# First attention of a fused two-layer block: projections ten units earlier, spread buffers in head, batch, token order

## Chip, cores and metric

The kernel runs on one core of one Trainium2 chip. The metric is the device time of one execution in microseconds (us). Before the change the median of three runs is 821.05 us (819.96 to 821.84).

## What is computed

`x` is 16 sequences of 128 tokens with 128 features, `ctx` has the same shape. Everything is float32.

```python
x = x + xattn0(layernorm(x), ctx)   # 16 heads of 8, biases on q, k, v and out
x = x + ffn0(layernorm(x))          # shared expert + 8 experts of 512, gelu, top-2 gates
x = x + xattn1(layernorm(x), ctx)   # 16 heads of 64
x = x + ffn1(layernorm(x))          # 8 experts of 352, silu(x W1) * (x W2), top-2
```

The change is in `xattn0`: `q = layernorm(x) @ Wq.T + bq`, `k = ctx @ Wk.T + bk`, `v = ctx @ Wv.T + bv`, a softmax over the 128 keys of each sequence and head, times `v`, and `@ Wo.T + bo`.

## The kernel before

**Groups, blocks, units.** The 2048 tokens are worked in NG = 4 groups of 512 tokens (BPG = 4 sequences). A group has QUADS = 4 blocks, one for each four heads, and a block has four units, one for each sequence. So there are NU = 64 units n = 0 to 63, UNITS = 16 in a group. One loop over n is written out for each engine, and every semaphore wait stands in program order in its engine's queue.

**A unit.** TensorE: `score(n+6)` (line 1005, queries x keys, only for the row maxima), `score_turned(n)` (lines 1021 and 1022: keys x queries with the maxima taken off), `weigh(n-1)` (line 1034, times v). VectorE: `row_max(n+6)` (line 1170), and once a block `shift` (line 1178), which spreads the maxima of the next block after `turn_max` (line 1012) has turned them. ScalarE: `exps(n)` (line 1108). At the end of a block come `copy_heads` (1119), `turn_heads` (1042) and `divide` (1192, 1195). Once a group come `values` (997), `turn_out` (1050) and `project_out` (1056).

**Keys and queries through memory.** Four heads of width 8 share one 128 x 128 matmul. For this one operand is "dense", the other is "apart": a buffer of 2048 columns in which the rows of head j (32 partitions) are non-zero only in head j's columns. A group's k and q are projected (`project`, line 990, into bank 6), rounded by ScalarE (`high`, line 1102) and completed by VectorE (`low`, line 1160), then stored by SyncE's queue in six DMAs (`store`, line 1267) into the DRAM tensor `stack`. From there each block is loaded twice, by `load_plain` for `score` and by `load_turned` for `score_turned`: one DMA for the dense operand (line 1278) and four for the spread one (line 1282) each. All of it is on SyncE's queue (SP): first the prologue's loads, then `store(0)`, two plain loads and one turned load, then for each block k: `store` if block k+2 begins a group, `load_plain(k+2)`, `load_turned(k+1)`. A load waits until the buffer's last reader is through, and for both stores of its group.

```python
if (k + 2) % QUADS == 0:
    store((k + 2) // QUADS)
load_plain(k + 2)
```

**Where a group's projections stand.** `project(g+1, k)` and `project(g+1, q)` are at u = 3 and u = 5 of group g's 16 units. The norm of the group ahead of them (`norm_stats`, `norm_power` on GpSimd, `norm_scale` on line 316, `norm_turn` on line 329, `norm_copy` on line 335) is at u = 0 to 4. Bank 6 holds in turn `turn_max`, the projections and the norm's transposes, each waiting for the read before it. Block 4(g+1), the first of group g+1, is first scored at n = 16g + 10.

**Prologue.** GpSimd sets constants, scales wq, takes `norm_power(0, 0)`, and clears `pick`, `shift`, the two key buffers (`wkq_hi`, `wkq_lo`), the two query buffers (`apart_q`) and parts of `v` (lines 2018 to 2021). VectorE's order is stats, `norm_scale(0, 0)`, `bq_scaled` (line 2035), for which ScalarE's first `high` waits. SP issues 28 loads and then four DMAs that zero the unused rows of `stack` (line 1975).

**After it.** `split_context` (lines 347 and 349) rounds the context for the second attention into `halves`, on VectorE at n = 13, 28, 45 and 51. Then the first expert layer runs; its expert 1 needs the gates (line 1569), and `head_weights` (lines 1442, 1450, 1452) stand in its steps j = 14 to 29.

Of the kernel before, what the change touches and what calls it, by code (L numbers as in the profile page):

```python
# [100 lines left out]
def row(t):  # L101
# [7 lines left out]
NORMS = [(2 * l + p, g) for l in range(2)  # L109
         for p, g in ((0, 0), (0, 1), (0, 2), (1, 0), (0, 3), (1, 1), (1, 2), (1, 3))]  # L110
# [4 lines left out]
CONTEXT_STEPS = [13, 28, 45, 51]  # L115
# [9 lines left out]
def norm_at(l, n, stage):  # L125

    g, u = divmod(n, UNITS)
    at = []
    if g < NG - 1 and OWN_STEPS[l].get(stage) == u:
        at.append((2 * l, g + 1))  # L130
    if 0 < g < NG and NEXT_STEPS[l].get(stage) == u:
        at.append((2 * l + 1, g - 1))
    return at
# [56 lines left out]
def build(nc, a, out):  # L190
# [6 lines left out]
    with ExitStack() as ctx:  # L197
# [721 lines left out]
        class FirstAttention:  # L919


            def __init__(self, stack):
# [10 lines left out]
                self.dense = {w: [b_(f"dense_{w}{i}_", [128, GROUP], F32R) for i in range(2)] for w in "kq"}  # L933
                self.apart = {"k": [wkq_hi, wkq_lo], "q": [b_(f"apart_q{i}_", [128, BPG * 512], F32R) for i in range(2)]}
# [11 lines left out]
                self.scaled, self.chosen = s("scaled"), s("chosen")  # L946
# [33 lines left out]
        def first_tensor(pe, A):  # L980
# [19 lines left out]
            def score(n):  # L1000
# [4 lines left out]
                pe.matmul(bank[n % 2][:, :], A.dense["q"][block % 2][:, tile(b)],  # L1005
                          A.apart["k"][block % 2][:, b * 512:(b + 1) * 512], start=True, stop=True).then_inc(A.scored, 1)
# [7 lines left out]
            def score_turned(n):  # L1014
# [4 lines left out]
                pe.wait_ge(A.turned_in[block % 2], 80 * (block // 2 + 1))  # L1019
                until(pe, A.exped, n - 1)  # L1020
                pe.matmul(ps[:, :], A.pick[:, tile(b)], A.shift[block % 2][:, :], start=True, stop=False)
                pe.matmul(ps[:, :], A.dense["k"][block % 2][:, tile(b)],  # L1022
                          A.apart["q"][block % 2][:, b * 512:(b + 1) * 512], start=False, stop=True).then_inc(A.turned, 1)
# [39 lines left out]
            pe.wait_ge(A.w_loaded, 16 * A.n_loads)  # L1063
            values(0)
            pe.wait_ge(A.chosen, 1)
            for n in range(A.ahead):
                score(n)
            turn_max(0)
            for n in range(NU + 3):
                if n + A.ahead < NU:  # L1070
                    score(n + A.ahead)
                if n < NU:
                    score_turned(n)
                if n % BPG == 2 and n // BPG + 1 < NU // BPG:
# [22 lines left out]
        def first_scalar(act, A):  # L1097
# [22 lines left out]

            act.wait_ge(bias_scaled, 1)
# [3 lines left out]
            for n in range(NU + 2):  # L1125
                if n < NU:
                    exps(n)
# [10 lines left out]
        def first_pool(p, A):  # L1138

            for n in range(NU):  # L1140
                if n == 4:
# [12 lines left out]
        def first_vector(v, A):  # L1154
# [72 lines left out]
            add_values(0)  # L1227
            for n in range(A.ahead):
                row_max(n)
            shift(0)  # L1230
            for n in range(NU + 4):
                if n + A.ahead < NU:
                    row_max(n + A.ahead)
                if n % BPG == 3 and n // BPG + 1 < NU // BPG:
# [9 lines left out]
                if n in CONTEXT_STEPS:  # L1244
                    split_context(v, CONTEXT_STEPS.index(n))
# [8 lines left out]
        def first_sync(sp, A):  # L1254

            def store(g):

                for job in range(2):
                    sp.wait_ge(bank6.read, bank6.done(("qk", 0, g, job)))
                    parts = (A.high[job], A.low[job], A.high[job]) if job == 0 else (A.high[job], A.high[job], A.low[job])  # L1260
                    if g >= 2 and job == 0:
                        last = QUADS * (g - 1) - 1
                        for buf in range(2):
                            sp.wait_ge(A.plain_in[buf], 80 * ((last - (last - buf) % 2) // 2 + 1))
# [836 lines left out]
```

## Time and profile before

| | |
|---|---|
| median of three runs | 821.05 us |
| the profiled execution | 820.39 us |
| its span in the trace | 818.6 us |
| TensorE busy | 677.5 us (83%) |
| VectorE busy | 539.8 us (66%) |
| ScalarE busy | 480.6 us (59%) |
| GpSimd busy | 288.8 us (35%) |
| mean granted TensorE clock | 0.946 |

The span counts from the first instruction to the last. The page divides it into 40 slices of 20.5 us, with a digit for the busy tenths of each engine in each. The first attention covers the first nine of them, up to about 190 us. A row of the timeline gives start, duration, engine, line, operation, out<-in and count, and in brackets how long the engine had been idle before and what ended that.

### The profile page before, as it was taken

The numbers are of one execution on the slowest core, as the hardware profiler recorded it, in microseconds if no ns is written. First come the engines' busy times: TensorE is split into PE (matmuls) and PEld (weight loads), VectorE is DVE, ScalarE is ACT, GpSimd is POOL, SyncE is SP. The second block draws the span as 40 slices with busy tenths as digits, with TensorE's granted clock in tenths as the row PEclk, the third lists the DMA queues.
The fourth block names the chain that finished last, engine by engine and source line by source line (L and its number), as shares of the span: only waits on it lengthen the run. The fifth ranks groups of instructions, "written<-read, shape, count | busy, mean of one in ns | idle before, by whom it ended". The sixth has DMA issues, their size and how long they took to land.

```text
span 818.6 us, 14481 instructions
## 1 busy us (share of the span) xinstructions
PE 677.5 (83%) x4254; PEld 516.8 (63%) x4254; DVE 539.8 (66%) x1309; ACT 480.6 (59%) x1263; POOL 288.8 (35%) x271
## 2 busy tenths in 40 slices
PE   1387777797886999999998999989999986869980
PEld 0244444455665777778686767757777766869980
DVE  5265565674756888877887775786686664747663
ACT  1033333346663888898787776666586642647762
POOL 6020202100202333331401585678646341625451
PEclk9999889899996999999999999999999997979995
DMA  5655454536999222201200033134000016769934
GB/s 158 212 165 166 122 171 133 144 100 87 226 144 230 78 77 77 77 31 46 106 0 1 2 128 120 60 106 157 31 33 28 2 24 223 283 218 336 339 145 154
DMA packets 69332, 101.06 MB, mean 123 GB/s; under 512 B 8556, under 2 KB 51952, under 8 KB 64400
## 3 DMA queue, kind: packets, MB, share of 16 engines
q1 hardware_dynamic: 50112, 87.34, 32.5%
q10 hardware_dynamic: 16656, 8.65, 8.1%
q0 software_dynamic: 2496, 4.24, 1.5%
q8 instruction: 33, 0.54, 0.3%
q14 instruction: 35, 0.29, 0.1%
HBM read 69.95 MB, written 31.16 MB: 124 GB/s over the span
## 4 chain that ended last, share of the span: by engine, by line
PE 53%; DVE 18%; DMA 11%; issue 9%; SPq 4%; ACT 3%; POOL 1%; DVEq 0%; POOLq 0%; ACTq 0%
PE bank L637 8%; PE bank L639 7%; PE bank L638 7%; PE bank L687 4%; DMA y<-slots 4%; PE bank L728 3%; PE bank L1484 3%; DVE hl__x L1547 3%; PE bank L1485 2%; PE bank L1486 2%; PE bank L710 2%; DVE xn L316 2%; DMA gate__x<-gate_rows 2%; PE bank L1005 1%; PE bank L1034 1%
## 5 line engine op out<-in xcount | busy, mean ns | idle before, releaser
L1547 DVE TENSOR_TENSOR hl__x<-h__x,hh__x 128x512 fp32r<-128x512 f32 x144 | 116.2, 823 | 39.7 <-ACT hh__x L1536 37.9
L1534 ACT ACTIVATE h__x<-bank,b 128x512 f32<-128x512 f32 x144 | 99.4, 690 | 51.3 <-PE bank L639 31.2
L1536 ACT ACTIVATE hh__x<-bank,b 128x512 fp32r<-128x512 f32 x144 | 98.2, 682 | 0.0
L1108 ACT ACTIVATE pt<-bank 128x512 f32<-128x512 f32 x64 | 38.3, 598 | 101.7 <-PE bank L1022 101.7
L311 POOL TENSOR_TENSOR rstd<-veps,minus_half 128x4 f32<-128x4 f32 x16 | 17.2, 1075 | 219.3 <-DVE veps L305 219.3
L783 ACT ACTIVATE p<-bank,negmax 128x128 f32<-128x128 f32 x256 | 90.4, 373 | 5.7 <-DVE negmax L837 5.7
L814 POOL TENSOR_TENSOR p<-p,rtotal 128x512 f32<-128x512 f32 x64 | 66.6, 1045 | 63.8 <-DVE rtotal L844 63.7
L1170 DVE TENSOR_REDUCE negmax_b<-bank 128x4 f32<-128x512 f32 x64 | 43.4, 687 | 55.1 <-PE bank L1005 55.0
L659 ACT ACTIVATE k_hi<-bank 128x512 fp32r<-128x512 f32 x64 | 38.2, 599 | 65.3 <-PE bank L639 63.8
L837 DVE TENSOR_REDUCE negmax<-bank 128x4 f32<-128x512 f32 x64 | 44.0, 688 | 44.1 <-PE bank L639 43.4
L1409 POOL TENSOR_TENSOR w_both<-w_raw,zeros 128x512 fp32r<-128x512 f32 x18 | 26.2, 1456 | 128.5 <-PE bank L1486 93.9
L1484 PE MATMUL bank<-hh__x,w_both 128*128 128x512 f32 x144 | 58.1, 404 | 9.8 <-DVE hl__x L1547 8.2
L1724 POOL DMA_INDIRECT picked<-out__s,goal x46 | 45.4, 987 | 51.2 <-DVE goal L1855 42.9
L637 PE MATMUL bank<-halves,w_both 128*128 128x512 f32 x144 | 58.4, 406 | 0.0
L1486 PE MATMUL bank<-hh__x,w_both 128*128 128x512 f32 x144 | 57.5, 399 | 0.0
L1485 PE MATMUL bank<-hl__x,w_both 128*128 128x512 f32 x144 | 57.5, 399 | 0.0
L639 PE MATMUL bank<-halves,w_both 128*128 128x512 f32 x144 | 57.0, 396 | 0.0
L638 PE MATMUL bank<-halves,w_both 128*128 128x512 f32 x144 | 57.0, 396 | 0.0
L783 ACT ACTIVATION_READ_ACCUMULATOR p<-bank,negmax 128x1 f32 x256 | 54.6, 213 | 0.0
L666 DVE TENSOR_TENSOR k_lo<-bank,k_hi 128x512 fp32r<-128x512 f32 x64 | 43.4, 678 | 16.3 <-ACT k_hi L659 15.2
L1862 DVE TENSOR_TENSOR h__s<-bank,act__s 128x256 f32<-128x256 f32 (+1 forms) x69 | 29.2, 423 | 25.6 <-ACT act__s L1801 24.3
L728 PE MATMUL bank<-pt,v 128*64 128x128 f32 x512 | 43.1, 292 | 0.0
(229 smaller groups left out, 1887.7 us busy)
## 6 DMA issues: line engine op xcount, KB each, us to landing
halves<-w_split SPq DMA_DIRECT2D x13, 1088.0 KB, 7.6
w_both<-w_split SPq DMA_DIRECT2D x10, 1088.0 KB, 8.0
w_split<-w_both SPq DMA_DIRECT2D x8, 1088.0 KB, 4.9
slots<-blank ACTq DMA_DIRECT2D x1, 8450.0 KB, 72.3
gate__x<-gate_rows SPq DMA_DIRECT2D x7, 1024.0 KB, 4.6
w_raw<-in_w SPq DMA_DIRECT2D x9, 512.0 KB, 4.0
dense_q<-stack SPq DMA_DIRECT2D x16, 256.0 KB, 2.9
dense_k<-stack SPq DMA_DIRECT2D x16, 256.0 KB, 2.7
```

The source lines that it names most:

```text
L637: pe.matmul(ps, w_lo, m_hi, start=True, stop=False)
L638: pe.matmul(ps, w_hi, m_lo, start=False, stop=False)
L639: return pe.matmul(ps, w_hi, m_hi, start=False, stop=True)
L728: ins = pe.matmul(ps[64 * half:64 * half + 64, col:col + 128], A.v[block % 2][:, at:at + 64], pt[:, tile(j)], start=True, stop=True)
L783: ins = act.activation(A.p[n % SLOTS][:, tile(j)], bank[n % 2][:, tile(j)], ACT.Exp, bias=negmax[:, col:col + 1], scale=1.0, accum_out=tot ...
L814: p.tensor_tensor(pr, pr, rtotal[:, s:s + 4].rearrange("p (h o) -> p h o", o=1).to_broadcast([128, 4, 128]), ALU.mult).then_inc(A.normed, 1)
L1484: pe.matmul(ps[:, :], lo, hh, start=(hb == 0), stop=False)
L1485: pe.matmul(ps[:, :], hi, hl, start=False, stop=False)
L1486: pe.matmul(ps[:, :], hi, hh, start=False, stop=(hb == X.nb - 1)).then_inc(X.h_used, 1)
L1534: act.activation(X.h[r][:, :], bank[r][:, :], ACT.Gelu, bias=bias).then_inc(X.acted, 1)
L1536: act.activation(X.h_hi[r][:, :], bank[r][:, :], ACT.Gelu, bias=bias).then_inc(X.hi_done, 1)
L1547: v.tensor_tensor(X.h_lo[r][:, :], X.h[r][:, :], X.h_hi[r][:, :].bitcast(F32), ALU.subtract).then_inc(X.lo_done, 1)
```

## The change

- `LEAD = 10`: the loops over n begin at -10. The projections, the own norm of a group (stats to bias) and with them the stores are placed by n + 10 in place of n. Group 1's stand in the prologue, `score` for n = 0 to 5 and `values(0)` too.
- The spread buffers are ordered head, batch, token. A load writes runs of 512 tokens where it wrote runs of 128; the matmul reads four runs of 128 columns where it read 512 in a row.
- `load_turned` loads two blocks with its five DMAs, into buffers twice as wide. One of these is the half of `halves` in which the split context was.
- ScalarE clears the spread buffers (`zeroed`), GpSimd's other clears go ahead of the scaling of wq. `bq_scaled` goes ahead of `norm_scale`.
- SP's prologue is in another order: the zero rows early, groups 2 and 3 of x and context and expert 0's weights after `load_plain(1)`; a store comes after the plain load of its step.
- `split_context` goes to steps j = 17, 21, 25, 29 of the expert layer.

```diff
+NORMS = [(p, g) for p in range(2) for g in range(NG)]
+CONTEXT_STEPS = [17, 21, 25, 29]
+LEAD = 10
...
+    own, step = divmod(n + LEAD, UNITS) if l == 0 else (g, u)
+    if own < NG - 1 and OWN_STEPS[l].get(stage) == step:
+        at.append((2 * l, own + 1))
...
+                self.dense_k = [b_(f"dense_k{i}_", [128, 2 * GROUP], F32R) for i in range(2)]
+                self.apart_k = [wkq_hi, wkq_lo]
+                self.apart_q = [halves[:, 2 * TOK:4 * TOK], b_("apart_q", [128, 2 * 4 * GROUP], F32R)]
...
             def projections(self, n):
-                g, u = divmod(n, UNITS)
+                g, u = divmod(n + LEAD, UNITS)
...
+                keys = A.apart_k[block % 2][:, :].rearrange("p (j b s) -> p j b s", j=4, b=BPG)[:, :, b, :]
...
+            for n in range(-LEAD, NU + 3):
+                if n + LEAD == 5:
+                    pe.wait_ge(A.w_loaded, 16 * A.n_loads)
+                    pe.wait_ge(A.chosen, 1)
+                if 0 <= n + A.ahead < NU:
                     score(n + A.ahead)
...
+            clear(A.apart_k[0])
+            clear(A.apart_q[0])
             act.wait_ge(bias_scaled, 1)
             high(0, 0)
             norm_copy(act, 0, 0)
             high(0, 1)
+            clear(A.apart_k[1])
+            clear(A.apart_q[1])
...
+            def load_turned(pair):
+                g, half = divmod(pair, 2)
+                if pair >= 2:
+                    sp.wait_ge(A.turned, 8 * (pair - 1))
+                landed, quads = A.turned_in[pair % 2], slice(2 * half, 2 * half + 2)
+                sp.dma_start(A.dense_k[pair % 2][:, :].rearrange("p (c t) -> p c t", c=2).bitcast(F32), stacked(g, 0, quads)
+                             ).then_inc(landed, 16)
+                spread(A.apart_q[pair % 2], stacked(g, 1, quads), landed)
...
+            for job in range(2):
+                store(0, job)
             sp.wait_ge(A.zero_rows, 64)
+            sp.wait_ge(A.zeroed, 1)
             load_plain(0)
+            sp.wait_ge(A.zeroed, 2)
             load_turned(0)
+            sp.wait_ge(A.zeroed, 3)
             load_plain(1)
+            for g in range(2, NG):
+                load_x(g)
+                load_ct(g)
+            load_weights(sp, X0, 0)
+            for job in range(2):
+                store(1, job)
+            sp.wait_ge(A.zeroed, 4)
             for k in range(blocks):
                 if k + 2 < blocks:
                     load_plain(k + 2)
+                if k % QUADS == QUADS - 1 and k + 1 < blocks - QUADS:
+                    for job in range(2):
+                        store(k // QUADS + 2, job)
+                if k % 2 and k + 1 < blocks:
+                    load_turned((k + 1) // 2)
...
+                    if zero and j in CONTEXT_STEPS:
+                        v.wait_ge(A0.turned, NU)
+                        split_context(v, CONTEXT_STEPS.index(j))
...
             norm_stats(v, 0, 0)
-            norm_scale(v, 0, 0)
             v.wait_ge(A0.kq_loaded, 64)
             v.tensor_scalar(A0.bq_scaled[:, :], A0.bias["q"][:, :], SCALE0, None, ALU.mult).then_inc(bias_scaled, 1)
+            norm_scale(v, 0, 0)
```

## Rows read from the trace of the kernel before

**Rows 1.** The page: TensorE's granted clock in 40 slices, in tenths.

```profile
PEclk9999889899996999999999999999999997979995
```

**Rows 2.** Waits of 0 to 170 us: total, times, longest, in us.

```profile
ACT k_hi L1102 <- DVE bq_scaled L2035: 7.4, 1, 7.4
```

**Rows 3.** Timeline of the start, 0 to 50 us.

```profile
7.06 9.93 DVE L316 TENSOR_SCALAR xn<-x,meanvar,rstd 128x128 f32<-128x128 f32 x4 [1.85 <-POOL rstd L311]
15.38 2.88 SPq L1975 DMA_DIRECT2D stack<-zeros  x4
24.05 0.52 SPq L1267 DMA_DIRECT2D stack<-k_hi  x1
27.20 0.74 SPq L1267 DMA_DIRECT2D stack<-q_lo  x1
30.98 0.34 SPq L1278 DMA_DIRECT2D dense_q<-stack  x1
36.02 1.19 PE L1005 MATMUL bank<-wkq_hi,dense_q 128*128 128x512 f32 x2 [11.80 <-DMA wkq_hi<-stack]
43.86 0.60 ACT L1108 ACTIVATE pt<-bank 128x512 f32<-128x512 f32 x1 [20.62 <-PE bank L1022]
47.06 1.11 DVE L316 TENSOR_SCALAR xn<-x,meanvar,rstd 128x128 f32<-128x128 f32 x4
47.12 0.60 ACT L1108 ACTIVATE pt<-bank 128x512 f32<-128x512 f32 x1 [1.38 <-PE bank L1022]
49.40 1.12 PE L990 MATMUL bank<-ct,wk 128*128 128x512 f32 x2 [0.61 <-DVE shift L1178]
52.09 0.66 PE L329 MATMUL bank<-ident,xn 128*128 128x128 f32 x4 [1.56 <-DVE k_lo L1160]
```

**Rows 4.** Timeline: the first scores of groups 1 and 3.

```profile
67.09 0.70 PE L1005 MATMUL bank<-wkq_hi,dense_q 128*128 128x512 f32 x1 [4.19 <-DMA wkq_hi<-stack]
...
150.29 0.79 PE L1005 MATMUL bank<-wkq_hi,dense_q 128*128 128x512 f32 x1 [4.44 <-DMA wkq_hi<-stack]
```

**Rows 5.** Timeline: `exps` of units 15, 16, 19, 20, with work between 19 and 20.

```profile
78.11 0.60 ACT L1108 ACTIVATE pt<-bank 128x512 f32<-128x512 f32 x1 [1.14 <-PE bank L1022]
79.75 0.60 ACT L1108 ACTIVATE pt<-bank 128x512 f32<-128x512 f32 x1 [1.04 <-PE bank L1022]
82.55 3.15 DVE L316 TENSOR_SCALAR xn<-x,meanvar,rstd 128x128 f32<-128x128 f32 x4
84.00 0.60 ACT L1108 ACTIVATE pt<-bank 128x512 f32<-128x512 f32 x1 [1.16 <-PE bank L1022]
92.32 0.60 ACT L1108 ACTIVATE pt<-bank 128x512 f32<-128x512 f32 x1 [3.27 <-PE bank L1022]
```

**Rows 6.** Timeline: a `values`, then `exps` of units 32, 48 and 63.

```profile
73.23 1.16 PE L997 MATMUL bank<-wv,ct 128*128 128x128 f32 x8
...
122.61 0.60 ACT L1108 ACTIVATE pt<-bank 128x512 f32<-128x512 f32 x1 [1.05 <-PE bank L1022]
164.82 0.60 ACT L1108 ACTIVATE pt<-bank 128x512 f32<-128x512 f32 x1 [1.97 <-PE bank L1022]
187.62 0.60 ACT L1108 ACTIVATE pt<-bank 128x512 f32<-128x512 f32 x1 [0.81 <-PE bank L1022]
```

**Rows 7.** DMA issues of 0 to 170 us: count, KB each, us to landing.

```profile
stack<-q_hi SPq DMA_DIRECT2D x8, 256.0 KB, 3.7
```

**Rows 8.** Windows: busy PE, PEld, DVE, ACT, POOL (count), clock, DMA share, GB/s.

```profile
20.00:36.00 16.00, 3.76 (x10) 2.47 (x11) 1.92 (x5) 1.01 (x2) 0.00 (x0) 1.00 0.73 232
```

**Rows 9.** Timeline: a context split, and the wait for the gates.

```profile
75.86 0.42 DVE L347 CAST halves<-ct 128x512 fp32r<-128x512 f32 x1
76.31 0.69 DVE L349 TENSOR_TENSOR halves<-ct,halves 128x512 fp32r<-128x512 f32 x1
...
251.89 1.22 PE L1442 MATMUL bank<-aw_raw_q_x,aw_raw_k_x 64*128 64x128 f32 x4 [9.25 <-DVE wkq_lo L1452]
253.00 1.60 POOL L1409 TENSOR_TENSOR w_both<-w_raw,zeros 128x512 fp32r<-128x512 f32 x1 [34.63 <-DMA w_raw<-in_w]
```

More of the change, by code:

```diff
@@ L1004, in score @@
                 until(pe, A.maxed, n - 1)
-                pe.matmul(bank[n % 2][:, :], A.dense["q"][block % 2][:, tile(b)],
-                          A.apart["k"][block % 2][:, b * 512:(b + 1) * 512], start=True, stop=True).then_inc(A.scored, 1)
+                keys = A.apart_k[block % 2][:, :].rearrange("p (j b s) -> p j b s", j=4, b=BPG)[:, :, b, :]
+                pe.matmul(bank[n % 2][:, :], A.dense_q[block % 2][:, tile(b)], keys, start=True, stop=True).then_inc(A.scored, 1)
             def turn_max(block):
@@ L1062, in first_tensor @@
             project(0, 1)
[L1063 to L1070, printed above, removed]
+            for n in range(-LEAD, NU + 3):
[3 more added lines that the diff above has]
+                if 0 <= n + A.ahead < NU:
                     score(n + A.ahead)
-                if n < NU:
+                if 0 <= n < NU:
                     score_turned(n)
-                if n % BPG == 2 and n // BPG + 1 < NU // BPG:
+                if n % BPG == 2 and 0 <= n // BPG + 1 < NU // BPG:
                     turn_max(n // BPG + 1)
@@ L1138, in first_pool @@
         def first_pool(p, A):
-            for n in range(NU):
-                if n == 4:
+            for n in range(-LEAD, NU):
+                if n == -5:
                     p.wait_ge(late_in, 16 * N_LATE)
@@ L1226, in first_vector @@
             v.wait_ge(A.w_loaded, 16 * A.n_loads)
[L1227 to L1232, printed above, removed]
+            for n in range(-LEAD, NU + 4):
+                if 0 <= n + A.ahead < NU:
                     row_max(n + A.ahead)
-                if n % BPG == 3 and n // BPG + 1 < NU // BPG:
+                if n % BPG == 3 and 0 <= n // BPG + 1 < NU // BPG:
                     shift(n // BPG + 1)
@@ L1252, in first_vector, with first_sync, spread, stacked @@
             add_out(NG - 1)
[L1254 to L1264, printed above, removed]
-                            sp.wait_ge(A.turned_in[buf], 80 * ((last - (last - buf) % 2) // 2 + 1))
-                    for i, part in enumerate(parts):
-                        sp.dma_start(stack[g % 2].rearrange("(a r) c -> a r c", r=32)[:, HD0 * i:HD0 * (i + 1),
-                                                                                   job * GROUP:(job + 1) * GROUP],
-                                     part[:, :].bitcast(F32)).then_inc(A.stored[job], 16)
-            def load(block, plain, whole, landed):
+        def first_sync(sp, A, load_x, load_ct):
+            def spread(wide, rows, landed):
+                for j in range(4):
+                    r = slice(32 * j, 32 * j + 32)
+                    to = wide[r, :].rearrange("p (j c t) -> p j c t", j=4, t=GROUP)[:, j, :, :].bitcast(F32)
+                    sp.dma_start(to, rows[r, :, :]).then_inc(landed, 16)
+            def stacked(g, job, quads):
+                return stack[g % 2].rearrange("(c p) t -> p c t", c=QUADS)[:, quads, job * GROUP:(job + 1) * GROUP]
+            def load_plain(block):
@@ L1279, in load @@
-                wide = A.apart[whole][block % 2][:, :].rearrange("p (b j s) -> p b j s", b=BPG, j=4).bitcast(F32)
-                for j in range(4):
-                    r = slice(32 * j, 32 * j + 32)
-                    sp.dma_start(wide[r, :, j, :], rows[r, col(whole)].rearrange("r (b s) -> r b s", b=BPG)
-                                 ).then_inc(landed[block % 2], 16)
-            def load_plain(block):
-                if block >= 2:
-                    sp.wait_ge(A.scored, 4 * (block - 1))
-                load(block, "q", "k", A.plain_in)
```

90 lines of the change are left out of this document (46 added, 44 removed).

## The prediction

> **What bounds the kernel now.** I read the page's slices first. The granted clock is at its full level (2.4 GHz) nearly everywhere, and dips in slices that belong to the first attention, up to 190 us, and once at the gates [rows 1]. The clock falls where TensorE has been idle, so the first attention is where it is kept waiting. Then the list of waits and the timeline, for what it waits for there. There are four kinds of place.
>
> The start: the first `exps` begins at 43.86. The queries' last store is issued at 27.20, because SP is busy with 28 loads and four zero-row DMAs until 18.26, these land, and only then does the first store start, at 24.05. The stores have landed at 30.98, the first score is at 36.02 [rows 3]. GpSimd's clears run beside `norm_scale`, which takes 9.93 us [rows 3], and `bq_scaled` stands behind it: ScalarE waits 7.4 us for that [rows 2].
>
> The group starts: the first score of groups 1 and 3 finds its keys 4.19 and 4.44 us late, that of group 2 in between [rows 4]. `project` at u = 3 and 5 leaves only five units for store, landing, load, landing.
>
> The work between units: between `exps` 19 and 20 lie 8.32 us, where the units around take 1.25 to 1.8. `norm_scale` takes 3.15 us beside GpSimd's weight split [rows 5], `project(k)` waits for `shift` to read bank 6, and `norm_turn` for `low` (at unit 3) [rows 3].
>
> The rest is the units themselves. A block without any of this takes 84.00 - 78.11 = 5.89 us [rows 5], 23.6 for a group. The groups took 79.75 - 43.86 = 35.9, then 42.9, 42.2 and 22.8 us [rows 3, 5, 6]. The last has no projections and no scores in its last six units.
>
> **The start, step by step.** Removed from SP ahead of `store(0)`: five loads (x and context of groups 2 and 3, weights), at 15.38 / 28 = 0.5 us each [rows 3]. So the stores start at 18.3 - 2.5 = 15.8, not at 24.05, provided k is there. It is: `bq_scaled` no longer waits for `norm_scale`, which without clears beside it should take 1.1, as at 47.06 [rows 3]. The k chain ends near 10. The q chain (norm turn, copy, a projection at the slow clock, high, low) ends near 16 to 17, and q's stores begin at 17.7. ScalarE's two clears ahead of `high(0, 0)` are 2048 and 4096 columns. A 512-column copy takes about 0.6 as `exps` does [rows 3]. Twelve times that is 7.2, and one start cost with the rest free would be 0.6 each: 1.2 to 7.2, I take 5. They start at 3, so they end by 8 (10 at worst) behind a store that cannot go before 15.8: no cost. Their cover is SP's queue; without it they would cost up to 2.
>
> From the first store to the plain load took 30.98 - 24.05 = 6.93, from there to the first score 5.04 [rows 3]. So `load_plain(0)` is at 22.7, the first score at 27.7. From the first score to the first `exps` took 7.84 [rows 3], set by the same three loads; the turned one is now two blocks (0.5 more), and `project(1, q)` and `values(0)` stand in between on TensorE, 1.1 each [rows 3, 6], half hidden: 1 more. First `exps` at 37.0, 6.9 earlier.
>
> Then it loses some again. Behind `load_plain(1)`, issued by 29.7, SP has five loads (2.5), `store(1)` (3.9), then `load_plain(2)` (2.2): 38.3, and 3 us to land. In bytes, 5 MB are asked for from 25 us on. A window at 0.73 DMA share moved 232 GB/s [rows 8], so all engines would move 318, and 5 MB take 15.7: 40.7, and the landing. I take 42 for `score(8)`, and 43.0 for `exps(2)`, which was at 47.12 [rows 3]. **Gain at unit 2: 4.1.** The ends: 7 if the data come in time, 1 if 3 us later.
>
> **Group 0 from unit 2.** It took 79.75 - 47.12 = 32.6. Now: 14 units of 5.89 / 4 are 20.6. `values` 0.9. Around n = 9 to 11 stand the projections of group 2: from `project(k)` to `norm_turn` 52.09 - 49.40 = 2.7 [rows 3], then 0.4 for the transposes not hidden. The wait for `shift` at u = 3 is gone, as at n = 9 the last shift was read two units before. `turn_max` at n = 10 now waits for `norm_copy`, which stands behind `exps(10)`: two ScalarE operations of 0.6 [rows 3], 1.2. `project(q)` 1.1, and 0.4 for cold starts: 5.8. Sum 27.3, and 0.4 for `norm_scale` beside one weight piece: 27.7. **Gain 4.9.**
>
> **Group 1** took 42.9. Now: 23.6, `values` 0.9, `turn_out` and `project_out` 0.7 and 1.1 (as the transposes and `values` [rows 3, 6]), the projections of group 3 5.8. At n = 27 `norm_turn(1, 0)` now comes right behind `project(3, q)` in bank 6 and waits for its high and low: 1.6 + 0.7. VectorE has two stats, two scales and an `add_out` within n = 22 to 26: 1.0. At n = 16 the first turned load of the group is late: SP waits at `store(2, q)` until its low at n = 11, then issues three stores (1.9) and five DMAs (2.3). With 3.7 to land [rows 7] that is 8 us behind the low, against some 6.5 us of units: 1.5. Its bounds are 0 and the 4.6 of before. Sum 36.8. **Gain 6.1.**
>
> **Group 2** took 42.2. Projections are all done, so: 23.6, 0.9, 1.8, `norm_turn(1, 1)` 0.7, its surroundings 0.9: 27.9. The turned load for n = 32 has 2.3 us more time, since `norm_turn(1, 0)` delays the units, not SP. **Gain 14.3.** Group 3 is unchanged: 0.
>
> **The context split** moves 4 x (0.42 + 0.69) us of VectorE [rows 9] into the expert layer. Steps 17 and 21 are ahead of the wait for the gates, which takes them in. At step 25 it stands ahead of `head_weights`, on which TensorE waits until 251.89 [rows 9]: 1.1 on the path, and 0.2 for step 29. Between 0 and 4.4; I take 1.3. In the attention its leaving is counted as nothing.
>
> GpSimd's split of the weights starts at 253.00 and takes 1.60 [rows 9]; a cast of the context that had to wait for such an operation whole would cost 1.6 each. The Trainium skill (SBUF — State Buffer, "Who interferes with whom") says that casts and tensor_scalar of VectorE may take the port pair shared with GpSimd, an exclusive lock held for a whole instruction. The trace agrees in `norm_scale`: 9.93 us for four beside the clears, 3.15 beside the weight split [rows 3, 5].
>
> **Sum.** 4.1 + 4.9 + 6.1 + 14.3 = 29.4, less 1.3: 28.1. The profiled execution took 820.39; 792.3. The median of the runs is 0.7 above it: **793 us**. Nothing behind the expert layer changes: the large DMA that blanks `slots` is started by ScalarE at the end of the attention and moves along, and so does the wait for the gates.
>
> **The rivals.**
> - *As forecast*, 0.52, own range 787 to 799.
> - *SP's queue or the DMA engines are the new bound*, 0.22. For it: SP issues 10 to 16 DMAs a block pair in strict order, a store's wait holds the loads behind it, and the start asks for 5 MB at once. Against it: runs of 2 KB where they were 512 bytes, and a share of 0.73 at most in the start. Price: 3 more at the start, 3 more at n = 16, 4 at n = 32: 803.
> - *VectorE beside GpSimd*, 0.10. For it: 9.93 and 3.15 us for a `norm_scale` that takes 1.11 alone [rows 3, 5]. If each of the three remaining `norm_scale` beside GpSimd takes 3.15, not 1.1, and the four context casts 1.6 each lie on the path: 3 + 5 = 8, so 801. By the rule of the Trainium skill above this would be the worst of it.
> - *More is gained*, 0.11: no stall at unit 2 and n = 16, and a clock without dips: 29.4 + 3 + 1.5 + 2: 786.
> - *Slower*, 0.04. The spread operand is now read in four runs, 2 KB or 4 KB apart, by 128 matmuls (64 of `score`, 64 of `score_turned`). The trace has no such read. If a run change cost TensorE time, 28.1 / 128 = 0.22 us for each matmul would eat the gain; at 0.3 each, a 40% longer matmul than the 0.70 to 0.79 of [rows 4], the time is 793 + 38 = 831.
> - *No change*, 0.01: the head start is lost in the expert layer's wait for the gates. Against it: that wait hangs on the expert layer's own start.
>
> **Range.** 785 takes in most of the larger gain, 806 both middle rivals with a microsecond or three to spare; outside stay the slower rival and the tails, under 2 in 10. Faster by over 0.2% (1.6 us, about what can be told from no change here): 0.95; within 0.2%: 0.01; slower: 0.04.
>
> **What would show each step.** The first store on SP near 16 and the first `exps` near 37, `exps` of unit 2 near 43 with a wait of `score` for plain keys before it; no TensorE wait for a DMA ahead of units 10, 26, 42, a short one at 16; the group from unit 32 near 28 us; a clock near full in slices 3 to 8; matmuls of lines 1005 and 1022 as long as before; the wait at the gates about as long as before, with VectorE's splits behind it. The forecast is wrong if a DMA wait of over 3 us stands at each group start still, if TensorE waits for VectorE's maxima in every unit, or if those matmuls are longer.

## Result and the profile after

The time after is 811.56 us (median of 4 runs, 809.05 to 813.0), beside 821.44 us (819.96 to 823.43) of the kernel before on the same chip: a ratio of 0.9875 [0.9842, 0.9908]. The change makes the kernel 1.2% faster. 793 us (785 to 806) had been predicted: the sign is right, 28.1 us were expected, and the two profiled executions differ by 7.4 (820.39 and 813.0). Their spans are 818.6 and 811.2 us, their mean clocks 0.946 and 0.940.

The page of after first: the span and TensorE's granted clock in 40 slices of 20.3 us. They answer to [rows 1].

```profile
span 811.2 us, 14435 instructions
PEclk9889889999988999999999999999999996979995
```

The clock was expected to be near full in slices 3 to 8; it still dips in most of the first attention. So TensorE is still kept waiting. The starts of `exps` say where (us; unit n = 0, 2, 16, 32 and 48 end what the prediction calls the start, unit 2 and groups 0, 1, 2):

| start of `exps` of unit | 0 | 2 | 16 | 32 | 48 | 63 |
|---|---|---|---|---|---|---|
| before | 43.86 | 47.12 | 79.75 | 122.61 | 164.82 | 187.62 |
| forecast | 37.0 | 43.0 | 70.7 | 107.5 | 135.4 | 158.2 |
| after | 39.38 | 47.59 | 82.94 | 123.74 | 155.64 | 178.44 |

Until unit 32 nothing has been gained. All of the gain, 9.2 us at the end of the attention, comes in group 2, the one that has no projections any more, and even there it is 10.3 us and not 14.3. The forecast's own milestones are the starts summed from its terms.

The waits of TensorE for data in 0 to 170 us (total, times, longest) have changed their kind:

```profile
PE bank L1028 <- issue: 10.2, 2, 6.3
PE bank L1012 <- DMA wkq_hi<-stack: 8.4, 2, 4.7
PE bank L1012 <- DMA wkq_lo<-stack: 3.2, 1, 3.2
```

Line 1012 is `score`, which waits for a plain load; before, such waits stood at every group start [rows 4]. Now three are left, all in the start (3.73, 3.18 and 4.70 us). Line 1028 is the first matmul of `score_turned`, which stands behind the wait for the turned load. The view calls its release "issue", but nothing else of it was outstanding; that it is the load, the experiments below show.

**The start.** The timeline of 5 to 50 us, answering to [rows 3]:

```profile
3.85 3.60 ACT L1128 ACTIVATE halves<-zeros 128x4096 fp32r<-128x4096 f32 x1
6.61 1.12 DVE L320 TENSOR_SCALAR xn<-x,meanvar,rstd 128x128 f32<-128x128 f32 x4 [1.50 <-POOL rstd L315]
15.97 0.58 SPq L1306 DMA_DIRECT2D stack<-k_hi  x1
23.23 0.34 SPq L1283 DMA_DIRECT2D dense_q<-stack  x1
27.37 1.22 PE L1012 MATMUL bank<-wkq_hi,dense_q 128*128 128x512 f32 x2 [3.73 <-DMA wkq_hi<-stack]
28.33 1.82 SPq L1269 DMA_DIRECT2D wkq_lo<-stack  x4
35.32 0.79 PE L1012 MATMUL bank<-wkq_lo,dense_q 128*128 128x512 f32 x1 [3.18 <-DMA wkq_lo<-stack]
37.15 1.86 SPq L1269 DMA_DIRECT2D wkq_hi<-stack  x4
45.90 0.80 PE L1012 MATMUL bank<-wkq_hi,dense_q 128*128 128x512 f32 x1 [4.70 <-DMA wkq_hi<-stack]
```

Up to the first score everything is where it was forecast (store 15.97 for 15.8, plain load 23.23 for 22.7, score 27.37 for 27.7). Then `load_plain(1)`, issued by 30.15, is not there until 35.32, and `load_plain(2)`, issued by 39.01, not until 45.90, 6.9 us later. The windows of that stretch, and of one at unit 16, say why (columns as in [rows 8]; the last two are the share of the 16 DMA engines and GB/s):

```profile
25.00:30.00 5.00, 2.63 (x5) 1.50 (x5) 1.29 (x2) 0.00 (x0) 0.00 (x0) 1.00 0.86 241
30.00:37.00 7.00, 3.58 (x15) 2.33 (x13) 3.39 (x6) 0.69 (x1) 0.00 (x0) 0.83 1.11 246
37.00:42.00 5.00, 3.84 (x14) 1.94 (x14) 2.36 (x4) 1.19 (x2) 0.00 (x0) 0.56 1.05 407
42.00:46.00 4.00, 0.10 (x1) 0.10 (x1) 0.00 (x0) 0.00 (x0) 0.00 (x0) 0.86 1.09 277
72.00:78.00 6.00, 3.46 (x32) 1.92 (x28) 3.58 (x8) 2.00 (x4) 0.00 (x0) 1.00 0.99 272
```

A share of 1 or above: all DMA engines are in use from 30 to 46 us. What they move at such a share is not one figure: 246 GB/s at 1.11, 407 at 1.05. In 25 to 46 us 241 x 5 + 246 x 7 + 407 x 5 + 277 x 4 = 6,070 KB are moved.

**Units 16 and 32.** The timeline around both:

```profile
69.62 0.75 DVE L1174 SCALAR_TENSOR_TENSOR q_lo<-bank,bq_scaled,q_hi 128x512 fp32r<-128x512 f32 x1 [1.94 <-ACT q_hi L1106]
70.40 1.17 SPq L1306 DMA_DIRECT2D stack<-q_hi  x2
71.61 0.61 SPq L1306 DMA_DIRECT2D stack<-q_lo  x1
72.26 0.60 SPq L1293 DMA_DIRECT2D dense_k<-stack  x1
72.90 3.23 SPq L1269 DMA_DIRECT2D halves<-stack  x4
74.71 0.60 ACT L1112 ACTIVATE pt<-bank 128x512 f32<-128x512 f32 x1 [1.14 <-PE bank L1030]
81.71 0.77 PE L1028 MATMUL bank<-shift,pick 128*128 128x512 f32 x1 [6.25 <-issue]
...
111.69 1.16 SPq L1306 DMA_DIRECT2D stack<-q_hi  x2
122.91 0.47 PE L1028 MATMUL bank<-shift,pick 128*128 128x512 f32 x1 [3.93 <-issue]
```

`low` of group 2's queries ends at 70.37. Behind it SP issues three stores (until 72.22) and five loads (until 76.13), and 5.6 us after the last of these `score_turned(16)` can start. The `exps` of unit 15 begins at 74.71, so the next was due at 76.4; TensorE stands still for 6.25 us. At unit 32 it is the same chain, 11.2 us from the first store to the matmul, and the units reach it 2 us later.

**The clock behind the waits.** Four windows of the changed kernel; the third column from the right is the granted clock, of which 0.5 is the lower level (1.2 GHz) and 1 the full one (2.4 GHz):

```profile
46.00:52.00 6.00, 6.00 (x30) 3.05 (x34) 2.66 (x4) 1.20 (x2) 0.00 (x0) 0.53 0.90 191
82.00:92.00 10.00, 9.87 (x75) 4.99 (x74) 4.40 (x8) 3.75 (x7) 0.00 (x0) 0.81 0.62 150
123.00:133.00 10.00, 9.87 (x75) 5.19 (x76) 4.40 (x8) 3.88 (x7) 0.00 (x0) 0.83 0.62 153
147.00:151.20 4.20, 4.20 (x29) 2.89 (x27) 1.43 (x3) 1.28 (x3) 0.00 (x0) 0.59 0.04 12
```

The first three stand right behind the waits at units 2, 16 and 32, the fourth behind a wait for VectorE at unit 43. So a late load costs its wait and then some units at a lower clock.

### The profile page after: what moved, and what is told of

Same layout as the page of the kernel before. It is cut to its first block, busy times and chain, and to the rows that moved or that the text cites. A ratio compares the mean times of both kernels' runs of the same rounds, so it can differ in the third digit from the quotient of the medians.

```text
span 811.2 us, 14435 instructions
## 1 busy us (share of the span) xinstructions
PE 679.4 (84%) x4254; PEld 516.7 (64%) x4254; DVE 531.2 (65%) x1309; ACT 491.3 (61%) x1267; POOL 281.9 (35%) x267
## 4 chain that ended last, share of the span: by engine, by line
PE 56%; DVE 18%; DMA 9%; issue 8%; SPq 4%; ACT 3%; POOL 1%; DVEq 0%; POOLq 0%; ACTq 0%
PE bank L641 9%; PE bank L643 8%; PE bank L642 8%; PE bank L691 4%; DMA y<-slots 4%; PE bank L732 3%; PE bank L1510 3%; PE bank L1511 3%; PE bank L1512 3%; DVE hl__x L1573 3%; PE bank L714 2%; PE bank L1041 2%; PE bank L1012 2%; DVE xn L320 2%; PE bank L1028 2%
## 5 line engine op out<-in xcount | busy, mean ns | idle before, releaser
L1112 ACT ACTIVATE pt<-bank 128x512 f32<-128x512 f32 x64 | 38.3, 598 | 92.5 <-PE bank L1030 92.5
L1184 DVE TENSOR_REDUCE negmax_b<-bank 128x4 f32<-128x512 f32 x64 | 43.6, 687 | 60.5 <-PE bank L1012 60.5
L1830 ACT ACTIVATE act__s<-bank 128x256 f32<-128x256 f32 (+1 forms) x69 | 26.4, 383 | 29.2 <-PE bank L643 26.5
```

## Experiments

All kernels are compared with the kernel before on the same chip. Each of the first seven is the changed kernel with one edit (in 2 with that of 1 too).

**1. Turned loads of one block.** The order head, batch, token stays; `load_turned` is again called in each step k, with one block.

```diff
-                pair, at = block // 2, block % 2 * BPG + b
-                pe.wait_ge(A.turned_in[pair % 2], 80 * (pair // 2 + 1))
+                pe.wait_ge(A.turned_in[block % 2], 80 * (block // 2 + 1))
...
-                if k % 2 and k + 1 < blocks:
-                    load_turned((k + 1) // 2)
+                if k + 1 < blocks:
+                    load_turned(k + 1)
```

> The changed kernel with load_turned for one block at a time again, everything else kept (lead, order of the spread buffers, prologue). It has 8 more turned loads, each of half the bytes. Theory A (size: the two-block load behind the stores is what is late, because it asks for 1 MB where it needs the first half): the waits of TensorE at units 16 and 32, 6.3 and 3.9 us in the changed kernel, fall to 1 us or less, and the time falls from 811.5 to about 803. Rival B (place: any turned load that stands behind the store of the queries is late): unit 16 still waits 4 us or more, time 808 to 811. Rival C (the smaller loads cost SP more issue time than they spare): time 811 or above.

803.63 us (800.56 to 806.34), ratio 0.9783 [0.9733, 0.9832]: faster than the changed kernel. Its timeline at unit 16 (line 1027 is `score_turned`'s first matmul here):

```profile
77.54 0.47 PE L1027 MATMUL bank<-shift,pick 128*128 128x512 f32 x1 [2.52 <-issue]
```

The first `exps` is at 36.19 and not at 39.38, TensorE waits 2.52 us at unit 16 for 6.25 and 1.84 at unit 32 for 3.93, and the attention ends (last `exps`) at 172.0 for 178.4. Five DMAs for two blocks do save SP issues, but they make the block that is needed wait for the one that is not. The wait at unit 2 stays (`score` at 45.32), so it has another cause.

**2. The same with the old order batch, head, token,** so that a load writes runs of 128 tokens and the matmul reads 512 columns in a row.

```diff
-                keys = A.apart_k[block % 2][:, :].rearrange("p (j b s) -> p j b s", j=4, b=BPG)[:, :, b, :]
+                keys = A.apart_k[block % 2][:, b * 512:(b + 1) * 512]
...
-                    to = wide[r, :].rearrange("p (j c t) -> p j c t", j=4, t=GROUP)[:, j, :, :].bitcast(F32)
-                    sp.dma_start(to, rows[r, :, :]).then_inc(landed, 16)
+                    to = wide[r, :].rearrange("p (b j s) -> p b j s", b=BPG, j=4)[:, :, j, :].bitcast(F32)
+                    sp.dma_start(to, rows[r, 0, :].rearrange("r (b s) -> r b s", b=BPG)).then_inc(landed, 16)
```

> As one_block, and the spread buffers in the old order as well (batch, head, token: runs of 128 tokens in each DMA, 512 columns in a row for each matmul). With this only the lead, the prologue and the moved context split are left of the change. Theory A (order of the buffers is neutral): within 2 us of one_block, landing of a spread load as before, 2.6 us. Rival B (long runs transfer faster): 3 to 6 us slower than one_block, more wait for data at unit 2. Rival C (reading four runs costs TensorE time): faster than one_block, with shorter matmuls.

804.42 us (803.97 to 805.32), 0.9786 [0.975, 0.9822], the same as experiment 1, and the attention ends at 171.9 and 172.0. The order neither costs TensorE anything in the four-run reads nor brings anything in the transfers.

**3. The turned load ahead of the stores** in the steps that have both; it still loads two blocks.

```diff
                     load_plain(k + 2)
+                if k % 2 and k + 1 < blocks:
+                    load_turned((k + 1) // 2)
                 if k % QUADS == QUADS - 1 and k + 1 < blocks - QUADS:
                     for job in range(2):
                         store(k // QUADS + 2, job)
-                if k % 2 and k + 1 < blocks:
-                    load_turned((k + 1) // 2)
```

> The changed kernel with the two-block load kept, but issued ahead of the group's stores at steps k = 3 and 7, not behind them. Theory A (the load is late because it stands behind a store that waits for the queries' low at unit 11): the waits at units 16 and 32 are gone, about 9 us, and the time is 802 to 804. Rival B (the load is late because of its size): the wait at 16 stays at 3 us or more. Rival C (the stores are now late): a wait for plain keys appears at units 26 or 42.

800.40 us (796.78 to 806.73, 5 runs), 0.9735 [0.97, 0.977]: 11 us less than the changed kernel, for two lines that change places. The timeline of SP and of unit 16:

```profile
62.03 1.88 SPq L1269 DMA_DIRECT2D halves<-stack  x4
76.87 0.19 PEld L1028 LDWEIGHTS bank<-shift,pick 128*128 128x128 f32 x1 [0.44 <-DVE shift L1192]
```

The load is issued at 62.03 where it was at 72.90. `score_turned(16)` waits 0.44 us for `shift`, as in any block, and the wait at unit 32 is gone too: the attention ends at 166.5, 11.9 earlier. This shows that the "issue" of line 1028 was the turned load standing behind a store that waits for `low`. The load itself needs nothing of that store.

**4. The late inputs moved further back**: x and context of groups 2 and 3 and the weights (1.5 MB) go behind step k = 1 in place of ahead of `store(1)`.

```diff
             load_plain(1)
-            for g in range(2, NG):
-                load_x(g)
-                load_ct(g)
-            load_weights(sp, X0, 0)
...
+                if k == 1:
+                    for g in range(2, NG):
+                        load_x(g)
+                        load_ct(g)
+                    load_weights(sp, X0, 0)
```

> The changed kernel with groups 2 and 3 of x and context and the first expert's weights (1.5 MB, five DMAs) loaded behind load_plain(3) and load_turned(1), not ahead of store(1). Theory A (the backlog of bytes ahead of load_plain(2) makes unit 2 wait 4.7 us): that wait falls below 1 us and the time falls by 4 to 5 us, to about 807. Rival B (the wait is set by SP's issue and the landing): the wait falls by the 2.5 us of the five issues only. Rival C (the inputs then come late for group 2's norm, or the backlog moves to load_plain(4)): no gain.

812.55 us (811.28 to 813.18), 0.9878 [0.9841, 0.9915]: no gain. The timeline:

```profile
42.84 0.60 ACT L1112 ACTIVATE pt<-bank 128x512 f32<-128x512 f32 x1 [1.49 <-PE bank L1030]
50.58 0.87 DVE L303 BATCH_NORM_STATS2 stats<-x 128x6 f32<-128x128 f32 x4 [2.02 <-DMA x<-in_x]
54.56 0.60 ACT L1112 ACTIVATE pt<-bank 128x512 f32<-128x512 f32 x1 [3.88 <-PE bank L1030]
```

Unit 2 is at 42.84, where the forecast had it, so the inputs were what held it. But group 2's norm, ten units earlier now, wants x at 48.6 and gets it at 50.58, and VectorE's maxima queue up behind it. Unit 16 is at 84.38, later than ever. The lead has given the inputs a due time.

**5. The inputs spread**: taken out of the prologue as in 4, with group 2's behind step 0, the weights behind step 1, group 3's behind step 2.

```diff
+                if k in (0, 2):
+                    load_x(2 + k // 2)
+                    load_ct(2 + k // 2)
+                if k == 1:
+                    load_weights(sp, X0, 0)
```

> The changed kernel with the 1.5 MB of later inputs spread: x and context of group 2 behind load_plain(2), the expert weights behind load_turned(1), x and context of group 3 behind load_plain(4). Theory A (1.5 MB ahead of store(1) cost 4.7 us at unit 2, and in the kernel with all of them late the gain was lost again because group 2's norm then waited for x): unit 2 is reached at about 43, unit 16 at 79 to 80 where it was 82.9, and the time falls by 3 to 4 us to 808. Rival B (whatever is taken from unit 2 returns at units 10 to 16, since the stores and the two-block load there set unit 16): unit 2 is earlier, unit 16 is not, time 811.

805.16 us (799.25 to 806.71, 5 runs), 0.9813 [0.9787, 0.9839]. Both ends are kept: unit 2 is at 41.30, the stats at 46.93 wait for nothing, unit 16 is at 75.56 for 82.94. Its turned load is still late (TensorE waits 5.59 us for it at 74.33).

**6. GpSimd's weight split taken away from the `norm_scale` at unit 42**: expert 0's pieces at n = 13, 15, 17, 19 and expert 1's at 33, 35, 37, 39, every second unit and not every fourth.

```diff
-                for e, first in enumerate((9, 33)):
+                for e, first in enumerate((13, 33)):
-                    if first <= n < first + 16 and (n - first) % 4 == 0:
-                        piece = (n - first) // 4
+                    if first <= n < first + 8 and (n - first) % 2 == 0:
+                        piece = (n - first) // 2
```

> The changed kernel with GpSimd's split of the expert weights at units 13, 15, 17, 19 and 33, 35, 37, 39 in place of every fourth unit from 9 and 33, so that none stands right behind a norm_power. Theory A (VectorE's norm_scale at unit 42 takes 3.15 us because GpSimd's split runs beside it, and TensorE waits for the shift behind it): norm_scale at unit 42 takes 1.1, the time from unit 42 to 44 falls from 6.7 to about 4 us, the kernel by 2 to 3 us. Rival B (the wait at unit 43 is the norm's chain, whatever GpSimd does): no difference within 1 us.

809.07 us (803.86 to 809.37), 0.983 [0.9789, 0.9872], an interval that overlaps that of the change itself. The timelines at unit 42, first of the changed kernel, then of this one, with its `norm_scale` at unit 26 ahead:

```profile
141.45 1.28 POOL L1435 TENSOR_TENSOR w_both<-w_raw,zeros 128x512 fp32r<-128x512 f32 x1
141.51 3.15 DVE L320 TENSOR_SCALAR xn<-x,meanvar,rstd 128x128 f32<-128x128 f32 x4
145.91 0.66 PE L333 MATMUL bank<-ident,xn 128*128 128x128 f32 x4 [2.63 <-DVE shift L1192]
```

```profile
102.64 3.99 DVE L320 TENSOR_SCALAR xn<-x,meanvar,rstd 128x128 f32<-128x128 f32 x4
143.48 1.12 DVE L320 TENSOR_SCALAR xn<-x,meanvar,rstd 128x128 f32<-128x128 f32 x4
```

`norm_scale` takes 1.12 us alone and 3.15 beside the split, and what stands behind it on VectorE, `shift`, comes late to TensorE. Without it units 42 to 44 take 4.6 us and not 6.7, 2.1 less (units 32 to 48 29.3 and not 31.9). But the edit moved the collision: the unit numbers only order GpSimd's queue, and nothing holds a piece back until its unit is reached. All four pieces of expert 1 now run right behind the norm of unit 25, and the `norm_scale` at unit 26 takes 3.99 us where it took 1.93. Units 16 to 32 take 43.0 us for 40.8 and the attention ends at 176.8 for 178.4. So the theory holds at unit 42, and a gain of the whole kernel is not shown. The Trainium skill (SBUF — State Buffer, "Who interferes with whom") calls the port pair that VectorE and GpSimd share an exclusive lock; the rows fit that.

**7. The context split ahead of the gates.**

```diff
-CONTEXT_STEPS = [17, 21, 25, 29]
+CONTEXT_STEPS = [17, 19, 21, 22]
```

> The changed kernel with the context's four splits at steps 17, 19, 21, 22 of the expert layer, all ahead of the wait for the gates, not at 17, 21, 25, 29. Theory A (the split at 25 is on the path): the stretch from the first gated sum to the layer's last gelu falls from 182.7 us to that of the kernel before, 181.5, so 1 us or a little more is gained, which the times of three rounds hardly tell. Rival B (they are hidden wherever they stand): that stretch stays.

809.53 us (808.06 to 812.4), 0.985 [0.9819, 0.9881]: not to be told from the change. The timelines at the gates, of the changed kernel and of this one:

```profile
238.98 0.75 DVE L1595 SCALAR_TENSOR_TENSOR weighted_x<-bank,b,gate__x 128x512 f32<-128x512 f32 x1 [8.48 <-DMA gate__x<-gate_rows]
240.98 0.42 DVE L351 CAST halves<-ct 128x512 fp32r<-128x512 f32 x1
242.80 1.22 PE L1468 MATMUL bank<-aw_raw_q_x,aw_raw_k_x 64*128 64x128 f32 x4 [8.82 <-DVE wkq_lo L1478]
```

```profile
239.07 0.75 DVE L1595 SCALAR_TENSOR_TENSOR weighted_x<-bank,b,gate__x 128x512 f32<-128x512 f32 x1 [6.01 <-DMA gate__x<-gate_rows]
241.82 1.23 PE L1468 MATMUL bank<-aw_raw_q_x,aw_raw_k_x 64*128 64x128 f32 x4 [5.73 <-DVE wkq_lo L1478]
```

A split behind the gates costs what it takes, on the path: 3.82 us from the first gated sum to TensorE's next work, 2.75 without it. But from the last `exps` of the attention to the first gated sum it is 60.5 us in the changed kernel and 62.9 here, so that from the last `exps` to the last gelu of the layer it is 243.0 us before, 243.3 after and 243.2 here. In these single executions the place of the split moves time from one side of the gates to the other.

**8. Experiments 3, 5, 6 and 7 in one kernel.**

> turned_first, inputs_spread, pieces_apart and context_before_gates together. If each does what its theory says and they are independent: 811.5 less 9 to 11, less 3, less 2.5, less 1: 794 to 796. If units 10 to 16 are set by the interlude of the projections and not by the loads, the start's gain is lost there: 797 to 799.

789.10 us (787.32 to 791.66), 0.9608 [0.9574, 0.9643]. The `exps` of units 0, 2, 16, 32, 48 and 63 in its timeline:

```profile
38.19 0.60 ACT L1112 ACTIVATE pt<-bank 128x512 f32<-128x512 f32 x1 [7.12 <-PE bank L1030]
42.17 0.60 ACT L1112 ACTIVATE pt<-bank 128x512 f32<-128x512 f32 x1 [2.10 <-PE bank L1030]
71.01 0.60 ACT L1112 ACTIVATE pt<-bank 128x512 f32<-128x512 f32 x1 [1.05 <-PE bank L1030]
107.67 0.60 ACT L1112 ACTIVATE pt<-bank 128x512 f32<-128x512 f32 x1 [1.05 <-PE bank L1030]
134.60 0.60 ACT L1112 ACTIVATE pt<-bank 128x512 f32<-128x512 f32 x1 [1.05 <-PE bank L1030]
157.38 0.60 ACT L1112 ACTIVATE pt<-bank 128x512 f32<-128x512 f32 x1 [0.81 <-PE bank L1030]
```

The forecast had 37.0, 43.0, 70.7, 107.5, 135.4 and 158.2. The time is 5 us below what was expected of this kernel. With its loads in time it follows the forecast's milestones within 1.2 us, and it takes 31.9 us less than the kernel before (821.03 on this chip), where the forecast had 28.1. That the milestones agree so closely is in part luck: group 0 takes 28.8 us for 27.7, group 1 36.7 for 35.3 (36.8 less its 1.5 of stall), group 2 26.9 for 27.9, and unit 2 comes 0.8 earlier. What the forecast lacked was the lateness of transfers, the clock behind it, and one collision.

**9. Experiment 8 without the lead**: projections, norms and stores where they were before; the prologue's new order, the two-block loads, the clears on ScalarE and the spread inputs stay, and the weight pieces are at n = 4 and 26 on.

```diff
-    own, step = divmod(n + LEAD, UNITS) if l == 0 else (g, u)
+    own, step = g, u
...
                 if k + 2 < blocks:
+                    if (k + 2) % QUADS == 0:
+                        for job in range(2):
+                            store((k + 2) // QUADS, job)
                     load_plain(k + 2)
```

> all_four with the lead taken out: the projections, own norms and stores of a group stand at u = 0 to 6 of the group ahead again and SP stores a group ahead of its first plain load, as in the kernel before; the new prologue, the two-block loads, the spread inputs and the early context split stay, and GpSimd's pieces are at 4 to 10 and 26 to 32. Theory A (the lead is worth the waits at the three group starts, 4.2 to 4.6 us each with a cold clock behind them, and the cheaper place of the projections): 12 to 18 us slower than all_four, 801 to 807, with waits of 4 us or more at units 10, 26 and 42 and units 0 to 4 no later. Rival B (the prologue and the order of the loads carry the gain): within 5 us of all_four.

811.11 us (807.35 to 812.74), 0.9904 [0.9867, 0.9941]. On the same chip the two kernels below have 788.64 and 791.05, so the lead is worth some 20 us once loads are in time, more than the 12 to 18 expected; the rest, with the mended order of loads, brings 1%. (The weight pieces stand elsewhere too; their part in the 20 us was not taken apart.) Three of its waits, at units 10, 26 and 42:

```profile
64.53 0.79 PE L1012 MATMUL bank<-wkq_hi,dense_q 128*128 128x512 f32 x1 [4.29 <-DMA wkq_hi<-stack]
100.33 0.79 PE L1012 MATMUL bank<-wkq_hi,dense_q 128*128 128x512 f32 x1 [2.98 <-DMA wkq_hi<-stack]
141.59 0.80 PE L1012 MATMUL bank<-wkq_hi,dense_q 128*128 128x512 f32 x1 [3.58 <-DMA wkq_hi<-stack]
```

These are the waits of [rows 4], which the lead takes away.

**10. Experiment 8 with `load_plain(1)` ahead of `load_turned(0)`.**

```diff
-            sp.wait_ge(A.zeroed, 2)
-            load_turned(0)
             sp.wait_ge(A.zeroed, 3)
             load_plain(1)
+            load_turned(0)
```

> all_four with load_plain(1) ahead of load_turned(0) in the prologue. Theory A (the first exps comes at 38 to 39 us and not at 37 because the two-block load, 1 MB, stands ahead of the plain keys of scores 4 and 5): first exps at 36 to 36.5, as with one-block loads, and 1 to 2 us less in all. Rival B (unit 0 then waits for the turned load as long): first exps not earlier than 38.

788.64 us (786.5 to 790.26), 0.9634 [0.9606, 0.9662]. The first `exps` comes 1.1 us earlier (37.09), unit 2 0.5 earlier (41.62), and the attention ends at 156.6 for 157.4. The time can't be told from experiment 8.

**11. Experiment 8 with the `norm_turn` behind the attention a unit later** (u = 12 of a group's 16 units in place of 11).

```diff
-NEXT_STEPS = [{"stats": 8, "power": 9, "scale": 10, "turn": 11, "copy": 12, "split": 14},
+NEXT_STEPS = [{"stats": 8, "power": 9, "scale": 10, "turn": 12, "copy": 13, "split": 14},
```

> all_four with norm_turn and norm_copy of the norm behind the attention at u = 12 and 13, not 11 and 12. Theory A (at unit 27 norm_turn(1, 0) waits 1.6 us behind the queries' high and low in bank 6, a collision that the lead made): the time from unit 27 to 28 falls by 1.5 us or more; the kernel by 1 to 3 us. Rival B (the wait moves to unit 28 or 29): no gain.

791.05 us (784.99 to 792.49), 0.9645 [0.9598, 0.9692]: in the time nothing that can be measured; the attention ends at 157.2 for 157.4. Within it the theory holds: unit 27 to 28 takes 2.95 us for 5.72, and group 1 34.6 for 36.7. But unit 2 comes 0.5 us later in this execution, and groups 0 and 2 take 0.6 and 0.7 us more.

**12. Both 10 and 11.**

> all_four with plain_first and norm_later. If both help and are independent, 785 to 787; if neither does, 788 to 790.

786.44 us (785.61 to 791.31, 5 runs), 0.9604 [0.9585, 0.9624]. The attention ends at 154.7, the lowest of all, 23.8 us earlier than in the changed kernel, and 1.9 earlier than in experiment 10 (156.6): with the later `norm_turn` group 1 takes 34.5 us and not 37.7. In time it can't be told from experiment 8; either is about 3% faster than the changed kernel and 4% faster than the one before.

## Why the prediction was wrong

The forecast of 793 us missed by 18.6 us, and 811.56 lies 5.6 us beyond the range. In the profiled executions 28.1 - 7.4 = 20.7 us are missing, and they go by its steps as follows.

**Removed stalls and the head of the start: right.** SP's first store, the plain load and the first score came within 0.5 us. The clears on ScalarE took 1.9 us (2048 columns) and 3.60 (4096) for the 5 that were taken for both, and cost nothing behind the store. `norm_scale` took 1.12 us. The waits for plain keys at units 10, 26 and 42 are gone, group 3 takes 22.8 us as before, and the matmuls on the spread operands take no longer (0.39 to 0.51 us at the full clock, and experiments 1 and 2 agree). One reading of the prediction was off without effect: the wait at group 2's start was 4.64 us, not between 4.19 and 4.44.

**The step that failed: the time a load takes to arrive.** The prediction knew the chain of the turned load at unit 16, "8 us behind the low, against some 6.5 us of units: 1.5". SP's stores took 1.85 us as taken (1.9). The five loads took 3.9 us to issue (2.3 taken) and the last landed 5.6 us behind its issue (3.7 taken, the landing of a 256 KB store in [rows 7]): 11.3 us, against 6.0 of units. The stall is 8.23 - 1.65 = 6.6 us at unit 16 (the gap between `exps`, less an ordinary one), not 1.5. At unit 32 no stall was forecast since 2.3 us more would be there; they were, and 3.9 us of stall were left. That is 5.1 + 3.9 = 9.0 of the missing 20.7. The landings of 0 to 170 us (count, KB each, us) are these in the changed kernel, then in the one before:

```profile
halves<-stack SPq DMA_DIRECT2D x16, 128.0 KB, 5.1
apart_q<-stack SPq DMA_DIRECT2D x16, 128.0 KB, 5.2
```

```profile
apart_q<-stack SPq DMA_DIRECT2D x58, 64.0 KB, 2.6
```

The load of two blocks takes twice as long to land, and it stood last in a queue whose head waits for the newest data.

**Unit 2: the start's bytes, 4.6 us.** The prediction had SP done with `load_plain(2)` at 38.3, and it was at 39.0. It had 5 MB at 318 GB/s from 25 us on, which is 40.7; moved were 6.1 MB by 46 us at 289 on average, since the loads issued behind `load_plain(2)` (plain 3, turned 1) share the engines with it (no run tested that share alone). The data came 6.9 us behind the issue, where 3 were taken. Experiments 4 and 5 bring unit 2 to 42.84 and 41.30, so the 1.5 MB of inputs ahead of `store(1)` are the cause. Unit 0 was 2.4 us late too, by the two-block `load_turned(0)` ahead of `load_plain(1)` (experiment 1 has it at 36.19, experiment 10 takes 1.1 us off), but that is no term of its own: with unit 0 at 36.19 unit 2 is still at 47.00. Executions with the same prologue (the changed kernel, experiments 3, 6 and 7) have unit 0 at 38.4 to 40.1 and unit 2 at 46.3 to 48.2.

**Groups 0 and 1 without their stalls: 1.1 and 1.6 us** more than forecast. Group 0 from unit 2 is 35.35 - 6.6 = 28.8 for 27.7, group 1 is 40.80 - 3.9 = 36.9 for 35.3 (36.8 less its 1.5 of stall). Much of it is the clock, for which the prediction had 0.4 us in group 0 ("cold starts") and nothing in groups 1 and 2. Units 2 to 4 take 4.4 us at a granted clock of 0.53, and 3.0 in experiments 4, 5, 10 and 12, where it is 1.00 (windows of 5, 10 and 12). Units 16 to 26 take 20.4 at 0.81 (in the first 10 us, as in the comparisons that follow), and 19.3 and 19.6 at 1.00 in experiments 3 and 8, where the load at unit 16 is in time. What sets the clock at units 2 to 4 is open: in experiment 8 TensorE waits only 0.47 us for that data and has 0.52 all the same. The later `norm_turn`, priced at 1.6 + 0.7, is worth 2.1 to 3.2 us in group 1 (experiments 11 and 12). The rest no run took apart.

**Group 2: 4.0 us.** 31.9 for 27.9, in three places. Units 32 to 42, behind the late load, take 16.9 us at a clock of 0.83, and 15.5 at 1.00 in experiments 3 and 8: 1.3. At unit 42 stands `norm_scale` beside a weight piece, for which the prediction allowed 0.4 us in group 0 and nothing here: 3.15 us for 1.12, and units 42 to 44 take 2.1 more than in experiment 6. Units 44 to 48 take 8.3 us at a clock of 0.59 in their first part; experiment 7, with the same `norm_scale` of 3.15, has 6.8 at 1.00: 1.6, and what sets the clock there is open. Against these 5.0 the forecast was 1.0 too high: experiment 8 has 26.9. The collision is the mechanism of the rival on VectorE. Of the `norm_scale` beside GpSimd one took its 3.15 us, two took 1.93 (unit 26) and 2.06 (prologue), and in group 0 it took 1.11. That rival's own sum does not come out either: three times 3.15 - 1.1 is 6, not 3.

These parts are read from single executions. Where nothing that differs should bear on it, the same group still varies by 1 us (group 1 takes 36.7 us in experiment 8 and 37.7 in experiment 10).

**The context split: 1.3 forecast,** 0.3 between the last `exps` and the last gelu. The whole loss behind the attention is 9.2 - 7.4 = 1.8, 0.5 more than forecast. 1.5 of it lie behind the last maxima of the second attention (659.0 to the span's end of 818.6 is 159.6 us before, 650.1 to 811.2 is 161.1 after), which the change doesn't touch. That stretch differs by up to 5 us between the single executions of these kernels, so nothing is put down to the change there.

Together: 4.6 + 9.0 + 1.1 + 1.6 + 4.0 + 0.5 = 20.8. The rival "SP's queue or the DMA engines are the new bound" had the right mechanism and all three places, and priced them at 3, 3 and 4 us: 803, where they cost 4.6, 5.1 and 3.9; the VectorE rival came true beside it for 2.1 us, and stretches at a low clock some 5 (1.4, 0.8 to 1.1, 1.3 and 1.6); both are within the terms of the groups. The forecast treated the rivals as alternatives, and they add.

## What to carry to other kernels

Moving producers earlier buys little until each load stands in its queue by the time its own data are ready (at the end of the attention 9.2 us here, 30.2 in experiment 8): a load for old data behind a store that waits for new data costs the full wait (experiment 3: two lines in another order, 11 us). Price a late load by its landing at the DMA share of its own stretch, and ask of a doubled transfer whether its first half is needed before its second. A lead of work also leads its inputs, so what is loaded late must be placed between two due times, the one it would delay and its own. Count behind a stall the units that run at the lower clock. And look in the trace where a side engine's work really runs: a place in its queue is not a time.

## What the runs showed of the hardware

With the DMA engines' share at 0.99 to 1.11, 64 KB loads for `score` landed up to 6.9 us behind their issue. 128 KB spread loads took 5.1 to 5.2 us (medians of 0 to 170 us), beside 2.6 us for 64 KB before. Issuing four spread loads took SP 3.23 us at 72.90, where it took 1.87 at 25.95 and 1.86 at 42.98, with the share at 1.09; so the share alone does not explain it, and the cause is open.

Runs of 512 tokens (2 KB) took the engines a little less than runs of 128: 27.90 MB in 0 to 170 us took a share of 55.3% in experiment 1 and 57.5% in experiment 2, with the same time. The same bytes in two-block loads took 61.7% in the changed kernel. TensorE's reads of four runs of 128 columns cost nothing (0.48 us for a `score` at the full clock, with either order).

After a stall of 6.25 us the next matmul of 512 columns took 0.77 us, in a window with a mean granted clock of 0.75 (76 to 82 us); after one of 3.93 us it took 0.47, and in experiment 1, after one of 1.84 us, 0.77. So the length of the stall alone does not say at what clock the work behind it runs.
